# Mamba block, gated MLP and Hadamard FFN on one core: dense steps placed in scan slots by a table

## What was changed

The plan with costs becomes a fixed table: (stage, block, number of steps, first slot, last slot), with a block's steps spread evenly over its slots. The order of PLAN, and with it the use of the three banks, is another: xb comes before out, dtr after z, gate f+1 before up f, w1 f+1 before w3 f, dtp0 before the last gate block, dtp1 before the last w3 block. The gating of the scan's two halves on VectorE stands one slot earlier (2 for 3, 35 for 36). The residual's input is loaded in slot 27 (before 44) and normalised in slot 57 (54), the next input's statistics begin in slot 59 (58), `kept` is written in slot 8 (5). The new POOL_PAIRS has the same entries as before. With the new ENDS, dtr ends in slot 10 (3), xb in 2 (6), dtp1 in 53 (52), the last w3 block in 53 (51), w2's first block in 57 (56), its second in 61 (61).

```diff
--- before.py
+++ after.py
@@ -26,7 +26,7 @@
 EPS = 1e-5
 LAST = TILES - 1
 PAIRS = U // 2
-POOL_PAIRS = [k for k in range(PAIRS) if k % 8 in (0, 3, 5)]
+POOL_PAIRS = [0, 3, 5, 8, 11, 13, 16, 19, 21, 24, 27, 29]
 DVE_PAIRS = [k for k in range(PAIRS) if k not in POOL_PAIRS]
 RUN = 4
 AHEAD = 3
@@ -52,62 +52,42 @@
 PRE = {"uT", "dtr", "xb", "dtp0", "dtp1", "c0"}
 MID = {"z", "c1"}
 
-PLAN = ([("c1", 0, 2, .86)]
-        + [("uT", k, 4, .2) for k in range(2)]
-        + [("dtr", 0, 2, .86)]
-        + [("out", k, 4, .43) for k in range(2)]
-        + [("xb", 0, 2, .86)]
-        + [("z", k, 2, .86) for k in range(2)]
-        + [("hT", k, 4, .2) for k in range(2)]
-        + [s for f in range(GB) for s in (("gate", f, 2, .86), ("up", f, 2, .86))] + [("gate", GB, 2, .86)]
-        + [("dtp0", 0, 1, .86)]
-        + [("down", k, 12, .43) for k in range(2)]
-        + [("c0", 0, 2, .86)]
-        + [("xT", k, 4, .2) for k in range(2)]
-        + [s for f in range(HB) for s in (("w1", f, 2, .86), ("w3", f, 2, .86))]
-        + [("dtp1", 0, 1, .86)]
-        + [("w2", k, 16, .43) for k in range(2)])
-
-GAP = 5
-AFTER = {("uT", 0): (None, 1), ("out", 0): (None, 3), ("hT", 0): (("out", 1), GAP), ("down", 0): (("gate", GB), 2),
-         ("c0", 0): (("down", 1), 3), ("xT", 0): (("down", 1), GAP)}
+PLAN = [
+    ("c1", 0, 2, 0, 0), ("uT", 0, 4, 1, 2), ("uT", 1, 4, 2, 2), ("xb", 0, 2, 2, 2), ("out", 0, 4, 3, 4),
+    ("out", 1, 4, 4, 5), ("z", 0, 2, 6, 8), ("z", 1, 2, 7, 9), ("dtr", 0, 2, 10, 10), ("hT", 0, 4, 11, 11),
+    ("hT", 1, 4, 11, 11), ("gate", 0, 2, 12, 12), ("gate", 1, 2, 12, 12), ("up", 0, 2, 13, 15),
+    ("gate", 2, 2, 15, 15), ("up", 1, 2, 15, 16), ("gate", 3, 2, 15, 19), ("up", 2, 2, 17, 19),
+    ("up", 3, 2, 19, 19), ("gate", 4, 2, 20, 22), ("up", 4, 2, 21, 22), ("dtp0", 0, 1, 24, 26),
+    ("gate", 5, 2, 24, 24), ("down", 0, 12, 26, 28), ("down", 1, 12, 29, 31), ("c0", 0, 2, 33, 36),
+    ("xT", 0, 4, 36, 36), ("xT", 1, 4, 36, 36), ("w1", 0, 2, 36, 36), ("w1", 1, 2, 37, 39), ("w3", 0, 2, 37, 38),
+    ("w1", 2, 2, 41, 41), ("w3", 1, 2, 41, 41), ("w1", 3, 2, 42, 42), ("w3", 2, 2, 42, 42), ("w3", 3, 2, 43, 45),
+    ("w1", 4, 2, 45, 45), ("w1", 5, 2, 45, 47), ("w3", 4, 2, 48, 48), ("w1", 6, 2, 49, 50), ("w3", 5, 2, 51, 51),
+    ("w3", 6, 2, 51, 51), ("w1", 7, 2, 52, 52), ("dtp1", 0, 1, 53, 54), ("w3", 7, 2, 53, 53),
+    ("w2", 0, 16, 55, 57), ("w2", 1, 16, 60, 61)
+]
+
 RING = 3
-FIRST_SLOT, LAST_SLOT = 0, 62
-X_SLOT = 58
-XL_SLOT = 54
-XO_SLOT = 44
-KEPT_SLOT = 5
-DT_STEP = 8
-SUM_COST = .9
-
-
-def place_steps(rate):
-
-    starts = [0.0]
-    for u in range(U + 8):
-        starts.append(starts[-1] + rate - SUM_COST * (u % 4 == 2))
-    at, s, slots, ends = starts[FIRST_SLOT], FIRST_SLOT, {}, {}
-    for q, (stage, k, n, c) in enumerate(PLAN):
-        if (stage, k) in AFTER:
-            before, gap = AFTER[stage, k]
-            at = max(at, starts[ends.get(before, 0) + gap])
-        if stage in ("w1", "w3"):
-
-            at, c = max(at, starts[s]), 0
+X_SLOT = 59
+XL_SLOT = 57
+XO_SLOT = 27
+KEPT_SLOT = 8
+DT_STEP = 1
+YG = 35
+Y1 = 2
+
+
+def place_steps():
+
+    slots, ends = {}, {}
+    for q, (stage, k, n, first, last) in enumerate(PLAN):
         for j in range(n):
-            while s < U and at + 1e-6 >= starts[s + 1]:
-                s += 1
-            if s >= U:
-                return None
+            s = first + j * (last - first + 1) // n
             slots.setdefault(s, []).append((q, j))
             ends[stage, k] = s
-            at += c
-        if stage in ("w1", "w3"):
-            at = starts[s + 1]
-    return (slots, ends) if s <= LAST_SLOT else None
-
-
-STEPS, ENDS = next(placed for placed in (place_steps(r / 100) for r in range(120, 300)) if placed)
+    return slots, ends
+
+
+STEPS, ENDS = place_steps()
 
 BANK = {step[:2]: q % RING for q, step in enumerate(PLAN)}
 
@@ -422,7 +402,7 @@
 
             def dense(q, j, i, par, on):
 
-                stage, k, n, _ = PLAN[q]
+                stage, k, n = PLAN[q][:3]
                 t = tile_of(stage, i)
                 ps = ring[q % RING]
                 if j == 0:
@@ -816,7 +796,7 @@
                         drive(i + (u + 2) // U, (u // 2 + 1) % PAIRS)
                     if units:
                         scan(i, par, u)
-                    if post and u == 3:
+                    if post and u == Y1:
                         gate_y(pt, other, 1)
                         gate_z(pt, other, 1)
                     if units:
@@ -838,9 +818,9 @@
                                 dve.wait_ge(a_dth, m + 1)
                                 V.tensor_tensor(st_dt[:, 1, :], ring[BANK[f"dtp{h}", 0]][:, :],
                                                 st_dt[:, 0, :].bitcast(F32), ALU.subtract).then_inc(v_dtl, 1)
-                    if units and u == 36:
+                    if units and u == YG:
                         gate_y(i, par, 0)
-                    if units and u == 37:
+                    if units and u == YG + 1:
                         gate_z(i, par, 0)
                     if post:
                         for k in range(2):
```

## The computation

```python
def selective_scan(x, dt, A, B, C):                 # 256 channels x 32 states, along the sequence
    dA = exp(dt[..., None] * A)
    h = dA * h + (dt * x)[..., None] * B
    y = einsum('bgpn,bgn->bgp', h, C)
def mamba(u):
    z, x, B, C, dt_raw = split(u @ in_proj_w.T)     # 256, 64, 64, 256, 128
    dt = softplus(dt_raw @ dt_proj_w.T + dt_proj_b)
    y = (selective_scan(...) + x * D_param) * silu(z)
    return y @ out_proj_w.T
def block(h0):                                      # h0 = layernorm(x)
    h = h0 + mamba(rmsnorm(h0, norm1_w))
    n = rmsnorm(h, norm2_w)
    return h + (silu(n @ gate_w.T) * (n @ up_w.T)) @ down_w.T      # 704 hidden
def ffn(x):                                         # W1, W3: 1024 x 256, W2: 256 x 1024
    return fwht(silu(x @ W1.T) * (x @ W3.T)) @ W2.T                # Walsh-Hadamard over 1024
x = x + block(layernorm(x))
x = x + ffn(layernorm(x))
```

## Baseline

| | before |
|---|---|
| time, median of 3 runs | 1240.99 us (1238.37 to 1241.42) |
| profiled execution, its own time | 1238.53 us |
| span in the trace | 1236.7 us |
| TensorE matmul busy | 1080.3 us (87%) |
| VectorE busy | 1022.8 us (83%) |
| GpSimd busy | 925.7 us (75%) |
| ScalarE busy | 605.5 us (49%) |
| granted TensorE clock, mean | 0.935 |

### One profiled run, no edit

How to read it: one execution, slowest core, us unless ns; L and a number is a source line. 1 busy time by engine, 2 the same in 40 slices (tenths; PEclk the granted TensorE clock), 3 DMA queues, 4 the chain that set the end, 5 groups by cost and what they waited for, 6 DMA issues and landing times. The chain is left out here.

```text
span 1236.7 us, 12998 instructions
## 1 busy us (share of the span) xinstructions
PE 1080.3 (87%) x3848; PEld 541.3 (44%) x3848; DVE 1022.8 (83%) x1161; ACT 605.5 (49%) x1092; POOL 925.7 (75%) x564
## 2 busy tenths in 40 slices
PE   2566769999898989999898989999898989898988
PEld 1221224445444454445444554445454544445445
DVE  3378989998898989998899889998999899996222
ACT  3645465545654455545654545545654545443210
POOL 0379998877998788876998788877998799874100
PEclk9676679999999999999999989999999999898889
DMA  5798976774767675774758575674856676550000
GB/s 201 183 248 174 204 174 137 151 165 109 189 137 168 139 180 135 160 164 109 186 126 184 132 175 137 155 167 115 192 132 143 141 187 140 121 109 17 1 0 17
DMA packets 99493, 176.38 MB, mean 143 GB/s; under 512 B 12960, under 2 KB 21600, under 8 KB 98784
## 3 DMA queue, kind: packets, MB, share of 16 engines
q1 hardware_dynamic: 98272, 171.36, 60.7%
q0 software_dynamic: 1152, 4.19, 1.0%
HBM read 150.34 MB, written 8.39 MB: 128 GB/s over the span
## 5 line engine op out<-in xcount | busy, mean ns | idle before, releaser
L959 POOL TENSOR_TENSOR h_s<-h_s,c_s 128x1024 f32<-128x1024 f32 x256 | 604.2, 2362 | 107.6 <-DVE h_s L772 97.6
L546 ACT ACTIVATE p_dt<-p_dt,an_s 128x512 f32<-128x512 f32 x512 | 334.4, 660 | 351.9 <-PE p_dt L408 351.5
L408 PE MATMUL p_dt<-kdt,pick_s 128*128 128x512 f32 x512 | 349.5, 694 | 61.6 <-DVE h_s L772 60.7
L772 DVE TENSOR_TENSOR_SCAN h_s<-p_dt,carry,bt_s 128x512 f32<-128x512 f32 x256 | 321.7, 1273 | 18.2 <-ACT p_dt L546 17.0
L772 DVE TENSOR_TENSOR_SCAN h_s<-p_dt,bt_s 128x512 f32<-128x512 f32 x256 | 305.5, 1213 | 36.5 <-ACT p_dt L546 27.7
L464 PE MATMUL p_r<-nT,w_s 128*128 128x512 f32 x512 | 243.9, 604 | 4.4 <-ACT nT L697 4.4
L939 POOL TENSOR_TENSOR bt_s<-bt_s,b_s 128x1024 f32<-128x1024 f32 x96 | 226.6, 2360 | 19.6 <-DMA bt_s<-dx_rows 19.5
L757 DVE TENSOR_TENSOR bt_s<-bt_s,p_b 128x1024 f32<-128x1024 f32 x160 | 193.1, 1207 | 8.0 <-DMA bt_s<-dx_rows 7.7
L408 PEld LDWEIGHTS p_dt<-kdt,pick_s 128*128 128x128 f32 x512 | 101.5, 202 | 208.8 <-DVE h_s L772 127.4
L453 PE MATMUL p_r<-nT,gu_s 128*128 128x512 f32 x352 | 169.9, 603 | 2.4 <-ACT nT L692 2.4
L419 PE MATMUL p_y<-h_s,ysel_s 128*32 128x512 f32 x1024 | 152.2, 669 | 16.6 <-POOL h_s L959 16.6
(11 more groups left out here) (85 smaller groups left out, 738.6 us busy)
## 6 DMA issues: line engine op xcount, KB each, us to landing
bt_s<-dx_rows SPq DMA_DIRECT2D x512, 256.0 KB, 5.3
kdt<-st_dt SPq DMA_DIRECT2D x64, 128.0 KB, 5.7
tok<-in_x SPq DMA_DIRECT2D x8, 512.0 KB, 7.1
xr_s<-xb_s SPq DMA_DIRECT2D x64, 64.0 KB, 4.0
dx_rows<-dx_s SPq DMA_DIRECT2D x16, 256.0 KB, 5.5
b_s<-xb_s SPq DMA_DIRECT2D x64, 64.0 KB, 5.0
xo<-in_x SPq DMA_DIRECT2D x8, 512.0 KB, 7.3
out<-res POOLq DMA_DIRECT2D x8, 512.0 KB, 6.8
```

The costliest lines, as they stand in the source:

```text
L408: nc.tensor.matmul(p_dt[DT_BANK[u]][:, :], sel, kdt[:, h, p // 16, :], start=True, stop=True)\
L546: A(p_dt[DT_BANK[u]][:, :], p_dt[DT_BANK[u]][:, :], ACT.Exp, scale=an_s[:, c:c + 1]).then_inc(a_dA, 1)
L772: V.tensor_tensor_scan(h_s[:, u % 8, :], p_dt[DT_BANK[u]][:, :], bt_s[:, u % 16, :], carry[:, u:u + 1] if par else 0.0, ALU.mult, ALU.add) ...
L959: G.tensor_tensor(h_s[:, two, :], h_s[:, two, :], c_s[:, h, :].unsqueeze(1).broadcast_to([P, 2, T]), ALU.mult)\
```

## Timing with the edit

Change in run time: -3.3%.

| | before | after |
|---|---|---|
| time, median | 1240.58 us (4 runs, 1238.37 to 1241.42) | 1198.55 us (4 runs, 1197.15 to 1201.99) |
| ratio after / before | | 0.9668, 95% interval 0.9643 to 0.9693 |
| profiled execution, its own time | 1238.53 us | 1197.15 us |
| span in the trace | 1236.7 us | 1195.4 us |
| VectorE busy | 1022.8 us | 1021.0 us |

VectorE does the same work in the same busy time. Its idle time (span less busy) falls from 213.9 to 174.4 us, by 39.5 us.

A forecast was written before the change was run, and what follows sets the result against it. With TensorE and VectorE both nearly always busy mid-kernel, only idle time elsewhere was open: 1 + 0.7 + 0.6 - 0.5 + 0.3 = 2.1 us a tile, about 15 us over seven tiles, giving 1226 us, range 1206 to 1248.

The forecast's parts named there:

- Faster, by waits removed outside TensorE's work: Whole kernel: idle time outside the W1/W3 stretch shrinks, 2.1 us a tile, about 15 us in all; chance of faster 0.64.
- The three waits that the prediction named: VectorE's 2.82 us before the second gating, a scan's 1.52 us at slots 6 to 8, scans' 1.41 and 2.21 us ending W3.
- Gain: 1 us: Second half's gating: the last sum of states comes about 2 us earlier, xb's wait for uT's copies returns about half.
- 1.7 us a tile for the head in all: Tile's first slots: 1 us from the earlier sum of states plus 0.7 us from dtr moved to slot 10.
- Gain: 1.2 us on VectorE, perhaps half of it on the tile: End of W3: softplus and the residual's normalisation stand three slots apart, shortening scans' ScalarE waits; 0.6 us in the sum.
- The reordered gate and W1 blocks give 0.3 us, as TensorE was already full: Gate and W1 blocks: new order gains only 0.3 us a tile, TensorE being busy 38.27 of 39 us in W1/W3.
- A loss of about 0.5 us: Slots 60 and 61: W2 steps come in bursts of eight after two empty slots, losing about 0.5 us a tile.
- The way to the other side: Slots 39, 40, 54, 58, 59 without dense work: TensorE may idle about 3 us a tile, ending at 1255 us; slower 0.21.

## Looking back

### Why the prediction was right in its way and wrong in its size

The main cause of the measured outcome, 1240.58 to 1198.55 us, is that VectorE, whose queue of scans runs through every slot, no longer waits at a few places of each tile: its idle time fell by 39.5 us, with its busy time all but unchanged (1022.8 and 1021.0 us). Two of the places were shown by moving one thing: a projection on TensorE, itself waiting, stood ahead of the sum of states that VectorE wanted, and a normalisation on ScalarE stood next to the table loads of the softplus, ahead of an exp. The third is the old order and slots of the W1 and W3 blocks. Undoing the new head of the tile (slots 0 to 10) alone cost 19.9 us, undoing the W1/W3/W2 stretch (slots 36 to 61) alone 24.5 us; together 44.4 us, against 42.0 us for the whole change.

- **Faster, by waits removed outside TensorE's work: right.** The three waits that the prediction named became shorter or went: 2.82 us ahead of the gating to nothing, 1.41 and 2.21 us at the softplus to 0.54 and 0.27 us, and the slots 8 to 11 became 1.25 us shorter. The sum, 2.1 us a tile and 15 us in all, was too small by more than half.

- **"Gain: 1 us" at the head, half given back by the xb projection: the term was too small.** The prediction took 1.7 us a tile for the head in all, 12 us over seven tiles; undoing it cost 19.9 us. The projection did wait for uT's copies, but 0.34 us only; slots 0 to 3 shrank by 1.98 us and slots 4 to 7 grew by 0.23 us. What makes the wait was shown by moving one step: in the old head, the first dtr projection, waiting for uT's copy, stood in TensorE's queue ahead of the last sum of states, and putting it behind the sum took 8.1 us off (1218.47 to 1210.42 us). The rest of the head's 19.9 us was not split by a run. The traces show 1.25 us a tile in slots 8 to 11, after xb had left slots 5 and 6, with 0.57 us of it lost again in slots 12 to 31; a first scan that starts at 51.2 us against 54.8 us with the old head (51.6 to 53.2 us in the other kernels with the new head), which the prediction took as unchanged; and the granted clock of TensorE. The 2.82 us were read where that clock was 0.50, its lower level: the same wait in the old head at the full clock was 1.54 us. In the middle of the kernel the trace before has eight such falls of the clock and the trace after two, by estimate 7 to 10 us, at 1.1 to 1.7 us for each where like slots can be compared. The prediction has no term for this, and whether fewer waits kept the clock up no run shows.

- **"Gain: 1.2 us on VectorE, perhaps half of it on the tile" at the softplus: a failed step.** Of 3.62 us of waits (1.41 and 2.21) it took 1.2 us, without a reason, and halved that to 0.6 us a tile, 4 us over seven tiles. With the residual's normalisation put back one slot behind the softplus, and nothing else, the kernel took 1210.37 us, 11.8 us more; slots 56 to 59 grew by 1.94 us a tile, for 2.07 us of normalising. Hardly any of it was hidden. The Trainium skill, "ScalarE: Activation LUTs", section "What ACT_TABLE_LOAD costs", gives 1283 ns for the load and about 1380 ns for a drain beside it. The trace agrees with the load, 1.28 us, and shows no such drain: softplus starts at 548.52 us behind a load of 547.23 us, and that load follows an exp that ran from 546.55 us for 0.66 us. A switch costs 1.3 us here.

- **"The reordered gate and W1 blocks give 0.3 us, as TensorE was already full": the step that failed most.** That is 2 us over seven tiles. With W1 and W3 alternating again in their old slots, and nothing else changed, the kernel took 1208.03 us: 9.5 us for order and slots together. The prediction read TensorE's 38.27 of 39 us as work that cannot shrink. The work did not shrink: TensorE's busy time from slot 36 to the end of the tile was 58.61 us in the changed kernel and 58.62 us with the old order. What shrank was idle time that stood behind the full stretch: from slot 54 on TensorE was idle for 2.30 us before, 0.67 us after and 2.12 us with the old order. On VectorE the gating product waited for the tanh of a W1 block (40.0 us before, 16.1 us after, 34.6 us with the old order). In both tables the tanh is placed one slot and its product two slots behind the end of the W1 block. Yet before, the tanh of the second block ended 0.03 us ahead of its product, which had waited 1.13 us, and after, 0.92 us ahead, with no wait. Whether the order or the wider spread over the slots does it was not separated. The gate blocks, by contrast, are worth nothing: their old order and slots put back gave 1199.46 us.

- **"A loss of about 0.5 us" for the W2 bursts: the wait is there, a net loss is not shown.** The last residual add waits 22.9 us in the new kernel for 12.4 us before, and with the whole old stretch back slots 60 to 63 are 1.57 us a tile shorter. But slots 52 to 55, which W2's first steps had left, are 2.10 us longer then. No run moved W2 alone. Of the stretch's 24.5 us the W1/W3 blocks took 9.5 and the residual 11.8, which leaves 3.2 us of gain for dtp1, W2 and the statistics together, about the spread of the runs.

- **The way to the other side, TensorE idle in slots without dense work, did not come about.** From slot 36 to the end of the tile TensorE's time not busy fell from 3.04 to 1.33 us in the tile looked at. The 1255 us given for it do not come out of its 3 us a tile: over seven tiles that is 21 us, which makes 1262 us from the time before or 1247 us from the forecast. The Trainium skill, "Perfetto Trace Analysis", section "Optimization Strategies", advises to keep the matmul engine as high in use as possible and to work on the engines that hold it up; the trace agrees in so far as TensorE's busy share rose from 87% to 90% while only waits of VectorE and the order of the queues were touched.

### What to carry to other kernels

Where two engines are both over nine tenths busy, list the waits of the one that paces the slots, by the instruction that waited, and price each at its length times its count before you discount it: here the wait at the gating, 12.0 us less in all, was worth 8.1 us, and 2.07 us of normalising in seven tiles, 14.5 us, were worth 11.8 us. A busy share near 100% on another engine in one stretch is no reason to halve them: look for that engine's idle time behind the stretch. Look at the granted clock of the rows that you price, too: one wait was 2.82 us at a clock of 0.50 and 1.54 us at the full clock. In each in-order queue, look for the step that itself waits and stands ahead of a result that others want, and move that step; do the same with any long instruction next to a table load.

### What the runs showed that had not been expected

- The parts of the change act in their own slots and little anywhere else: undoing the W1/W3 order changed slots 0 to 31 by 0.01 us in all, undoing the head slots 48 to 63 by nothing. So two undone parts add up, 19.9 and 24.5 us against 42.0 us.
- TensorE's busy time in the profile moves with the granted clock. The 3848 matmuls took 1080.3 us before, at a mean clock of 0.935, and 1069.9 us after, at 0.943; with the old W1/W3 order put back they took 1063.9 us, at 0.948, though that kernel was 9.5 us slower than the changed one.
- Moving one instruction group of 2.07 us on ScalarE by two slots moved the kernel by 11.8 us, though ScalarE is busy half the time (603.6 of 1195.4 us).
